# The first K and V blocks projected from x before its mean is taken off, with the mean put right at eviction

**Trace summary.** How to read it: one execution, slowest core, us unless ns; L and a number is a source line. 1 busy time by engine, 2 the same in 40 slices (tenths; PEclk the granted TensorE clock), 3 DMA queues, 4 the chain that set the end, 5 groups by cost and what they waited for, 6 DMA issues and landing times.

```text
span 3147.2 us, 64000 instructions; the slowest of 8 cores (3139.7 to 3147.2 us)
## 1 busy us (share of the span) xinstructions
PE 3070.1 (98%) x21584; PEld 1674.0 (53%) x21584; DVE 1803.3 (57%) x4159; ACT 1547.3 (49%) x3042; POOL 61.6 (2%) x120
## 2 busy tenths in 40 slices
PE   5799999999999999999999999999999999999999
PEld 4545555555555555555555555555444444444444
DVE  1567777777777777777777777787411111111111
ACT  0037767776777767776777777777400000000000
POOL 2000000000000000000000000000000000000000
PEclk9899999999999999999999999999999999999999
DMA  9721111111111111111111111117344444454442
GB/s 153 117 44 36 35 27 34 35 36 37 36 30 29 35 37 38 35 33 26 37 36 37 35 38 24 36 35 242 100 107 103 115 109 99 114 113 96 113 114 67
DMA packets 72603, 206.61 MB, mean 66 GB/s; under 512 B 8288, under 2 KB 24288, under 8 KB 61408
## 3 DMA queue, kind: packets, MB, share of 16 engines
q0 software_dynamic: 16704, 102.87, 19.3%
q1 hardware_dynamic: 55584, 99.65, 10.1%
HBM read 255.55 MB, written 49.81 MB: 97 GB/s over the span
## 4 chain that ended last, share of the span: by engine, by line
PE 93%; DMA 2%; DVE 2%; ACT 1%; issue 1%; another core or an unknown queue 1%; POOL 0%; DVEq 0%; ACTq 0%; POOLq 0%; SPq 0%
PE pp L340 41%; PE pp L447 27%; PE p_pt L401 8%; PE p_o L420 7%; PE ps L387 7%; PE pp L434 1%; DMA xn<-xC 1%; ACT ptt L530 1%; PE pg L301 0%; ACT pr L543 0%; DVE xn L621 0%; DMA wg<-Wblk 0%; DMA OTs<-ost 0%; PE prt L302 0%
## 5 line engine op out<-in xcount | busy, mean ns | idle before, releaser
L340 PE MATMUL pp<-xn,wg 128*128 128x512 bf16 x6144 | 1568.2, 381 | 19.6 <-DVE xn L621 10.0
L818 DVE TENSOR_REDUCE negm<-ps 128x1 f32<-128x1024 f32 (+7 forms) x768 | 701.2, 913 | 243.8 <-PE ps L387 189.9
L530 ACT COPY ptt<-p_pt 128x1024 bf16<-128x1024 bf16 (+7 forms) x768 | 585.7, 763 | 447.0 <-PE p_pt L401 443.5
L340 PEld LDWEIGHTS pp<-xn,wg 128*128 128x128 bf16 x6144 | 542.3, 98 | 421.1 <-issue 37.8
L447 PE MATMUL pp<-xn,wg 128*128 128x512 bf16 x2816 | 631.1, 379 | 0.5 <-ACT xn L558 0.4
L840 DVE TENSOR_TENSOR outst<-pp,ost 128x512 f32<-128x512 f32 x128 | 88.5, 691 | 703.4 <-PE pp L447 703.4
L543 ACT ACTIVATE pr<-ps,negm 128x1024 bf16<-128x1024 f32 (+7 forms) x512 | 479.3, 936 | 7.7 <-DVE negm L818 7.1
L577 ACT ACTIVATE ost<-pp 128x512 bf16<-128x512 f32 x120 | 71.6, 597 | 800.2 <-PE pp L434 800.1
L447 PEld LDWEIGHTS pp<-xn,wg 128*128 128x128 bf16 x2816 | 266.9, 98 | 321.7 <-issue 19.4
L401 PEld LDWEIGHTS p_pt<-const_sb,pr 128*128 128x128 bf16 x4352 | 302.0, 98 | 178.7 <-issue 18.3
L401 PE MATMUL p_pt<-const_sb,pr 128*128 128x128 bf16 x4352 | 368.3, 219 | 12.2 <-ACT ptt L530 8.4
(11 more groups left out here) (82 smaller groups left out, 1359.0 us busy)
## 6 DMA issues: line engine op xcount, KB each, us to landing
wg<-Wblk POOLq DMA_DIRECT2D x48, 1024.0 KB, 8.4
xs<-xT SPq DMA_DIRECT2D x128, 256.0 KB, 4.3
outT<-outst SPq DMA_DIRECT2D x128, 256.0 KB, 3.3
wg<-Wo_blk POOLq DMA_DIRECT2D x22, 1024.0 KB, 9.4
xn<-xC POOLq DMA_DIRECT2D x32, 512.0 KB, 68.9
OTs<-ost SPq DMA_DIRECT2D x124, 128.0 KB, 1.7
xn<-OTs SPq DMA_DIRECT2D x4, 3968.0 KB, 14.8
wgx<-Wo_blk POOLq DMA_DIRECT2D x10, 1024.0 KB, 9.5
```

Of the source, the lines that this page charges most:

```text
L340: mm = t.matmul(p_pr[p % 2][:], wg[o % 2][:, hb * 128:(hb + 1) * 128], xn[c][:, hb * TC:(hb + 1) * TC], start=(hb == 0), stop=(hb == NHB - 1))
L530: a.copy(ptt[s % NPT][:, 0:n], p_pt[:, 0:n]).then_inc(s_teva, 1)
L818: v.tensor_reduce(negm[:, k:k + 1], p_s[s % 2][:, 0:nb * 128], AX.X, ALU.max, negate=True).then_inc(s_max, 1)
```

**Old kernel.**

| what | before |
|---|---|
| time, median of 2 runs (lowest to highest) | 3149.14 us (3147.72 to 3150.55) |
| the profiled execution: its own time, and its span on the slowest core | 3149.05 us, 3147.2 us |
| spans of the 8 cores | 3139.7 to 3147.2 us |
| granted TensorE clock, mean of the 8 cores | 0.993 to 0.995 |
| PE, DVE, ACT busy, share of the span | 98%, 57%, 49% |
| PE busy in the first two of 40 equal slices (78.7 us each) | 5 and 7 tenths; 9 or more in all the rest |
| mean busy share of the 16 DMA engines in those slices | 9 and 7 tenths |

**Task.**

```python
xn = (x - mean(x)) / sqrt(var(x) + 1e-5)
q, k, v = xn @ Wq.T, xn @ Wk.T, xn @ Wv.T            # 4096 -> 4096, 1024, 1024
q, k = rope(q), rope(k)
s = softmax(causal(q @ k.T / sqrt(128))) @ v @ Wo.T
logits = xn @ Wr.T; gates = softmax(top2(logits))    # 4 experts
delta = sum_e gates_e * ((xn @ A_e.T) @ B_e.T) * 4   # rank 16
return x + s * silu(delta)
```

**Patch.**

- The start stage projects K and V of the first two blocks from x as loaded. With w the sum of the weights over the features, (x - m) W = x W - m w: `pe_weight_sums` computes w once for each of the two blocks (32 matmuls with one column), and `dve_evict_kv`, on VectorE instead of ScalarE, evicts PSUM plus `mbf` times w.
- TensorE's order in the start: a chunk's K and V eighths (`pe_kv`) are interleaved with the same chunk's sums instead of following its centering.
- `dve_center` runs in two halves after the evictions, once both projections of the chunk are done; the first users of the centered x are the Q units (o = 2), which wait for `s_xn` of their chunk.
- Block 0's weights have a buffer of their own, `wk`; block 1 stays in `wg[1]`, and block 2 goes to `wg[0]`, which is free from the start, so its load waits for nothing and is issued behind the last load of x. W0 is loaded after four eighths of x0 and W1 after all eight.
- V's transposes of the start go to the upper half of the `p_gm` bank. The last chunk's rank, gates and `mid` move from the start into the slots (40, 41 and 44), its deviation transpose to slot 34.
- Small buffers are laid out in another order; `wk` lies where K, V and query buffers of the attention lie later.

```diff
--- before.py
+++ after.py
...
@@ -219,8 +215,18 @@
             gmax = sb(p0, "gmax", [128, 4], F32)
             gsum = sb(p0, "gsum", [128, 4], F32)
             grec = sb(p0, "grec", [128, 4], F32)
-            gm = sb(p0, "gm", [128, 256], BF16)
+            wsum = sb(p0, "wsum", [128, 2], F32)
+            ones = sb(p0, "ones", [128, 128], BF16)
+            csum = sb(p0, "csum", [128, 68], F32)
+            ssq = sb(p0, "ssq", [128, 4], F32)
+            gsq = sb(p0, "gsq", [128, TC], F32)
+            aw = sb(p0, "aw", [128, NHB * NR], BF16)
+            wk = sb(p0, "wk", [128, 4096], BF16)
     kt, vt = [kt0, kt1], [vt0, vt1]
+
+    def weights(o):
+        return wk if o == 0 else wg[o % 2]
+
 
     with ExitStack() as p3:
         wgx = sb(p3, "wgx", [128, 4096], BF16)
...
@@ -277,7 +286,20 @@
         sem(n) for n in ("s_st", "s_dl", "s_sig", "s_gate", "s_mul", "s_out"))
 
     vt_at = {4 * p + 3 + 2: p for p in range(START - 1, NPU) if OBS[PU[p][0]][0] == "V"}
-    rstd_at, mid_at = 4 * START, 4 * START + 3
+    rstd_at, mid_at, gates_at = 4 * START + 2, 4 * START + 12, 4 * START + 8
+
+    def wait_evicted(e, p):
+
+        if p < START:
+            e.wait_ge(s_kv, p + 1)
+        else:
+            e.wait_ge(s_pev, p + 1 - START)
+
+    def wait_weights(e, o):
+        if o == 0:
+            e.wait_ge(d_wk, 16)
+        else:
+            e.wait_ge(d_w[o % 2], 16 * ((o + 1) // 2))
 
 
     def pe_column_sums(t):
@@ -286,6 +308,18 @@
         for hb in range(NHB):
             mm = t.matmul(p_cs[:, 0:68], ones[:], aw[:, hb * NR:hb * NR + 68], start=(hb == 0), stop=(hb == NHB - 1))
         mm.then_inc(s_cs, 1)
+
+    def pe_weight_sums(t, o):
+
+        if o == 0:
+            t.wait_ge(s_csum, 1)
+        else:
+            t.wait_ge(s_wsum, 1)
+        wait_weights(t, o)
+        for hb in range(NHB):
+            mm = t.matmul(p_cs[:, 0:1], weights(o)[:, hb * 128:(hb + 1) * 128], ones[:, 0:1],
+                          start=(hb == 0), stop=(hb == NHB - 1))
+        mm.then_inc(s_ws, 1)
 
     def pe_sums(t, c, eighths):
 
@@ -318,8 +352,7 @@
 
     def pe_mid(t, c):
         t.wait_ge(s_gm, c + 1)
-        if c >= 1:
-            t.wait_ge(s_mid2, 2 * c)
+        t.wait_ge(s_vev, c + 1)
         for b in range(4):
             mm = t.transpose(p_gm[0:64, b * 128:(b + 1) * 128], gm[:, b * 64:(b + 1) * 64], ident)
         mm.then_inc(s_gmt, 1)
@@ -328,47 +361,75 @@
         o, c = PU[p]
         if k == 0 and x == 0:
             if c == 0:
-                t.wait_ge(d_w[o % 2], 16 * (o // 2 + 1))
+                wait_weights(t, o)
             if p >= 2:
-                if OBS[PU[p - 2][0]][0] == "V":
+                if p - 2 >= START and OBS[PU[p - 2][0]][0] == "V":
                     t.wait_ge(s_vev, VT_CNT[p - 2])
                 else:
-                    t.wait_ge(s_pev, p - 1)
-        if p < START and o == 0:
-            t.wait_ge(s_xn, 8 * c + 2 * k + x + 1)
+                    wait_evicted(t, p - 2)
+            if p >= START and o == 2:
+                t.wait_ge(s_xn, 8 * (c + 1))
         for hb in range(8 * k + 4 * x, 8 * k + 4 * x + 4):
-            mm = t.matmul(p_pr[p % 2][:], wg[o % 2][:, hb * 128:(hb + 1) * 128], xn[c][:, hb * TC:(hb + 1) * TC],
+            mm = t.matmul(p_pr[p % 2][:], weights(o)[:, hb * 128:(hb + 1) * 128], xn[c][:, hb * TC:(hb + 1) * TC],
                           start=(hb == 0), stop=(hb == NHB - 1))
         if k == 3 and x == 1:
             mm.then_inc(s_proj, 1)
 
+    def v_psum(p):
+        return p_gm[:, TC:2 * TC] if p < START else p_v[p % 2]
+
     def pe_transpose_v(t, p):
-        t.wait_ge(s_pev, p + 1)
+        wait_evicted(t, p)
+        if START > p >= 2:
+            t.wait_ge(s_mid2, 2 * VT_CNT[p] - 2)
+        elif p < START:
+            t.wait_ge(s_wsum, 2)
         for b in range(4):
-            mm = t.transpose(p_v[p % 2][:, b * 128:(b + 1) * 128], qraw[p % 2][:, b * 128:(b + 1) * 128], ident)
+            mm = t.transpose(v_psum(p)[:, b * 128:(b + 1) * 128], qraw[p % 2][:, b * 128:(b + 1) * 128], ident)
         mm.then_inc(s_vt, 1)
+
+    def pe_kv(t, c, eighths):
+
+        for e in eighths:
+            pe_eighth(t, 2 * c, e // 2, e % 2)
+            pe_eighth(t, 2 * c + 1, e // 2, e % 2)
 
     def pe_start(t):
         pe_column_sums(t)
-        pe_sums(t, 0, range(8))
-        for c in range(NC):
-            pe_along(t, 2 * c)
-            for k in range(4):
-                pe_eighth(t, 2 * c, k, 0)
-                pe_eighth(t, 2 * c, k, 1)
-            if c >= 1:
-                pe_transpose_v(t, 2 * c - 1)
-            if c + 1 < NC:
-                pe_sums(t, c + 1, range(3))
-            for k in range(4):
-                pe_eighth(t, 2 * c + 1, k, 0)
-                pe_eighth(t, 2 * c + 1, k, 1)
-            if c + 1 < NC:
-                pe_sums(t, c + 1, range(3, 5))
-                pe_along(t, 2 * c + 1)
-                pe_sums(t, c + 1, range(5, 7))
-                pe_mid(t, c)
-                pe_sums(t, c + 1, range(7, 8))
+        pe_sums(t, 0, range(4))
+        pe_weight_sums(t, 0)
+        for e in range(4):
+            pe_eighth(t, 0, e // 2, e % 2)
+        for e in range(4, 8):
+            pe_sums(t, 0, [e])
+            pe_eighth(t, 0, e // 2, e % 2)
+        pe_weight_sums(t, 1)
+        for e in range(4):
+            pe_eighth(t, 1, e // 2, e % 2)
+        pe_along(t, 0)
+        for e in range(4, 8):
+            pe_eighth(t, 1, e // 2, e % 2)
+        for c in range(1, NC):
+            pe_sums(t, c, [0])
+            if c >= 2:
+                pe_along(t, 2 * c - 2)
+            pe_sums(t, c, [1])
+            pe_transpose_v(t, 2 * c - 1)
+            pe_sums(t, c, [2])
+            pe_kv(t, c, [0])
+            pe_sums(t, c, [3])
+            pe_kv(t, c, [1, 2])
+            pe_along(t, 2 * c - 1)
+            pe_sums(t, c, [4])
+            pe_kv(t, c, [3, 4])
+            pe_sums(t, c, [5])
+            pe_kv(t, c, [5])
+            pe_mid(t, c - 1)
+            pe_sums(t, c, [6])
+            pe_kv(t, c, [6])
+            pe_sums(t, c, [7])
+            pe_kv(t, c, [7])
+        pe_along(t, 2 * NC - 2)
 
     def pe_scores(t, s):
         h, i, b, nb, end = CHUNKS[s]
...
@@ -518,9 +579,8 @@
         for c in range(NC):
             act_mean(a, c)
             act_rstd(a, c)
-            act_evict_projection(a, 2 * c)
-            act_gate_exp(a, c)
-            act_evict_projection(a, 2 * c + 1)
+            if c + 1 < NC:
+                act_gate_exp(a, c)
 
     def act_evict_transposed(a, s):
         n = CHUNKS[s][3] * 128
@@ -581,6 +641,8 @@
         for sl in range(4 * START, END_SLOT):
             if sl % 4 == 0 and START < sl // 4 <= NPU:
                 act_evict_projection(a, sl // 4 - 1)
+            if sl == gates_at + 1:
+                act_gate_exp(a, NC - 1)
             for s in STEPS.get(sl, []):
                 if 0 <= s - T_LAG < NCHK and on_scalar(s - T_LAG):
                     act_evict_transposed(a, s - T_LAG)
@@ -602,6 +664,9 @@
         v.tensor_copy(identf[:], ident).then_inc(s_one, 1)
         v.wait_ge(s_cs, 1)
         v.tensor_copy(csum[:], p_cs[:, 0:68]).then_inc(s_csum, 1)
+        for o in (0, 1):
+            v.wait_ge(s_ws, o + 1)
+            v.tensor_copy(wsum[:, o:o + 1], p_cs[:, 0:1]).then_inc(s_wsum, 1)
 
     def dve_mean(v, c):
         v.wait_ge(s_sum, 8 * (c + 1))
@@ -612,12 +677,26 @@
         v.tensor_copy(bass.AP(wide, 0, [[TC, 128], [128, 4], [1, 128]]),
                       bass.AP(ncol, 0, [[4, 128], [1, 4], [0, 128]])).then_inc(s_wide, 1)
 
+    def dve_evict_kv(v, p):
+
+        o, c = PU[p]
+        v.wait_ge(s_mbf, c + 1)
+        v.wait_ge(s_wsum, 2)
+        v.wait_ge(s_proj, p + 1)
+        if c >= 1:
+            if OBS[o][0] == "V":
+                v.wait_ge(s_vt, VT_CNT[p - 2])
+            else:
+                v.wait_ge(s_rope, ROPE_CNT[p - 2])
+        v.scalar_tensor_tensor(qraw[p % 2][:], mbf[c % 2][:], wsum[:, o:o + 1], p_pr[p % 2][:],
+                               ALU.mult, ALU.add).then_inc(s_kv, 1)
+
     def dve_center(v, c, eighths):
         m_bc = bass.AP(mbf[c % 2], 0, [[TC, 128], [0, 4], [1, TC]])
         for q in eighths:
             x4 = bass.AP(xn[c], 4 * q * TC, [[NHB * TC, 128], [TC, 4], [1, TC]])
             if q == 0:
-                v.wait_ge(s_mbf, c + 1)
+                v.wait_ge(s_proj, 2 * c + 2)
             v.tensor_tensor(x4, x4, m_bc, ALU.add).then_inc(s_xn, 1)
 
     def dve_var(v, c):
...
@@ -686,8 +765,16 @@
             v.wait_ge(s_pv, 96 * (g - 1))
         if p < START:
             v.wait_ge(s_rstd, c + 1)
-        v.tensor_tensor(vt[g % 2][:, 4 * c:4 * c + 4, :], bass.AP(p_v[p % 2], 0, [[1024, 128], [128, 4], [1, 128]]),
+        v.tensor_tensor(vt[g % 2][:, 4 * c:4 * c + 4, :], bass.AP(p_gm if p < START else p_v[p % 2], TC if p < START else 0, [[1024, 128], [128, 4], [1, 128]]),
```

(65 more changed lines are left out.)

**Effect.** New time over old: 0.9921, so faster.

| | before | after |
|---|---|---|
| time, median | 3149.81 us | 3123.62 us |
| ratio of the times (95% interval) | | 0.9921 (0.991 to 0.9932) |
| spans of the 8 cores | 3139.7 to 3147.2 us | 3118.0 to 3121.4 us |
| PE busy in the first two of 40 slices | 5 and 7 tenths | 6 and 8 tenths |
| first scores of the attention, median of the 8 cores (lowest to highest) | 193.5 us (191.1 to 198.1) | 168.8 us (167.2 to 170.4) |

The account below looks back on a forecast made before the run. Everything behind the start was taken as bound by TensorE, so the start's gain passes on whole: 3149 - 30.5 + 5 = 3123 us, taken as 3122, range 3111 to 3135.

Parts of the forecast that it names:

- The start's gain passes to the end whole: The change acts on the first 180 us of 3147; everything behind is bound by TensorE and passes gain or loss on.
- 28 us for a chunk: TensorE's time per chunk in the start: sums 12.6 us, two projection units 13.8 us, plus transposes and short waits for VectorE.
- the last V at 145 us: End of the start's V projections: chunk 0's V ends near 61 us, then three chunks of 28 us.
- the first Q unit at 148.5: First projection behind K and V: waits 3 us for the mean and K's eviction, starts near 148.5 instead of 179.1 us.
- 30.5 us won at the first Q unit: Gain at the start of the first Q unit, near 148.5 us instead of 179.1, before some is given back.
- 3.5 of them by the third weight block's earlier load: Before, last V ended at 175.6 us and the third weight block landed at 179.1; after, it lands about 139 us.
- a chunk's projections wait for mean and centering: Cause named for the old start: each chunk's projections wait for its mean and its centering, 9.17 us on VectorE.
- 5 us given back by late VectorE work: Behind the last V, VectorE has statistics, centering, trig and K's rotation until about 166 us; 5 us of the gain lost.
- the third Q unit would stall 3 us: Behind the start's K and V: qraw stays taken until about 166 us, so the third Q unit stalls some 3 us.
- The 2 us for the router: Where the attention scores begin: the last router work lands there and costs 2 us more.

**Why the prediction was right.**

The forecast was 3122 us in a range of 3111 to 3135; the kernel takes 3123.62 us instead of 3149.81. The end and most of the way there held; three things within did not: the share of the third weight block's load, the size and place of what is given back, and a wait for the rotary tables that was not named. That the sum came out within 2 us is in part luck: on the slowest core the first Q unit (a unit is one projection of 32 matmuls over a chunk, and this one is the first behind the start's K and V) began 1.9 us earlier than forecast, and 2 us more were given back behind it. The "first scores" are the first matmul of the attention scores, where the start ends.

**The main cause.** K and V of a chunk no longer wait for the chunk's mean and for its centering on VectorE, so TensorE projects while the chunk is still being loaded. With the addition of the mean to x simply left out of the kernel before, and nothing else touched, the kernel gained 12.6 us (ratio 0.996, 0.9945 to 0.9975) and reached its first attention scores 13.4 us earlier. With the change in place but each chunk's sums ahead of its projections, so that they no longer wait for the mean but for the whole chunk, it took 3132 us: 9 of the 25 us come from filling the time under the loads. In the profile of the change PE is busy 28.0 us of the 28 from 61 to 89 us, with the DMA share at 1.03; before, it was busy 33.2 us of the 50 from 40 to 90 us, at a mean granted clock of 0.83. The fewer waits also left TensorE less time at half the granted clock before the first scores: 18.8 us instead of 34.1 in the median core. By an estimate that is at most 7.7 us of the gain, half of the difference, if TensorE was busy through all of it; no run prices it apart.

**The start's gain passes to the end whole.** Right but for 2 us. From the first scores to the end core 0 took 2949.1 us before and 2951.0 after.

**28 us for a chunk, the last V at 145 us, the first Q unit at 148.5.** Right within 2 us: 144 us and 146.6 us. The sum of 12.6 us for the Gram and router products and 13.8 us for two projections at 6.91 us each held because TensorE ran at the full granted clock (1.00 in all three chunks). The Trainium skill, "TensorE: Matmul & The Clock Gate", section "Wait — 56ns, not 53.3ns?", gives a start-to-start time of 215.7 ns for 512 columns at 2.4 GHz and 426.7 ns at 1.2 GHz. The traces agree: 32 matmuls in 6.91 us are 216 ns each, and behind a wait, on one core of the kernel before, matmuls started 427 ns apart at a granted clock of 0.50.

**30.5 us won at the first Q unit, 3.5 of them by the third weight block's earlier load.** The sum was near (32.8 us on the slowest core, 30.6 in the medians of the cores); the share of the buffer was not. The 3.5 us were the time from the last V unit's end, 175.6 us, to the block's landing at 179.1. The wait of 3.4 us for that block was one of core 0; other cores stood 0 to 2.8 us. With the buffer and the early load as the only change the kernel took 3144.4 to 3147.4 us against 3146.4 to 3149.7, a ratio of 0.9994 (0.9982 to 1.0007). A term read from the slowest core counts only as far as the next core allows. The Trainium skill's rule to issue a DMA early and wait on it late ("DMA: Bandwidth & Descriptors", section "Rules for kernel authors") is what this part of the change does; the run shows it worth next to nothing here, as the load had come nearly in time already: the median core stood about 1 us for it.

**What the prediction left out.** Before, VectorE stood 24.0 us for the rotary tables in chunk 0, ahead of the next chunk's mean. With the tables loaded in four pieces, the first ahead of the second half of the next chunk, and nothing else changed, that wait fell to 9.6 us and the kernel before gained 5.7 us (ratio 0.9982, 0.9969 to 0.9994). The prediction counted the new schedule from the end of its work, which needs no ledger of the old waits; so the total held without this item, and only its explanation, "a chunk's projections wait for mean and centering", was too narrow.

**5 us given back by late VectorE work.** Too small, and the place half wrong. Of the 32.8 us at the first Q unit the slowest core kept 25.8, so 7.0 were given back: 5.1 up to the first scores, 1.9 behind them; in the median core it was 6 and 2. The step said that the third Q unit would stall 3 us for the buffer that K's late rotation holds, and that router work would cost 2 us. The third unit did not stall. Instead the first one stood 4.2 us in its middle for the transpose of the deviation, which VectorE wrote behind half of the last chunk's centering (4.63 us), and 2 us more went at half the granted clock behind that wait. By this wait the first two Q units were already late, and the eviction of the first, held until K was rotated at 163.15 us and done at 163.85, came ahead of the third's start at 167.0 us. With the centering left out of the changed kernel the wait vanished and it took 3116.4 to 3117.4 us, 6 to 7 us less. The 2 us for the router were seen in size: 2951.0 instead of 2949.1 us behind the first scores, with a wait of 1.3 us for `mids`, the router's last product, in front of the first transposes of the attention; no run took the router's work out to show that it is the cause.

**Where the parts stand together.** From 193.5 us (first scores, median core, before), the own buffer gives 0.7 us, the tables 6.8 and the missing centering 13.4, each alone; all three in one give 18.6, 2.3 us less than their sum, so they overlap little. The change gives 24.7 with the centering kept: it starts the projections before the mean too, and pays some 6 us back for the centering that now stands ahead of the deviation. The one part that no run separated is the mean's own chain (transpose and ScalarE copy) from the interleaving; it stays in the difference.

**What to carry to other kernels.**

Where a matmul's input is shifted by something known only at the end of a reduction, project the raw input and put the shift right at eviction with a sum of the weights: the matmuls then run while the data arrive, and the vector engine's pass over the data can follow. Count what that pass then delays: whatever the next stage needs first (here the deviation, 0.42 us of work behind 4.6 us of centering) belongs ahead of it. No run tried that order, and the trace says that the deviation alone would not be enough: with its wait gone the third Q unit would start near 161 us (161.4 with the centering left out), but K's rotation, behind the centering too, lets the first unit's eviction end only at 163.85 us, so by an estimate about 3 of the 6 us would come back. And read a wait on all cores before pricing it; the slowest core's may be its own.

**What the runs showed of the hardware.**

The eight cores run the same program but reach the same instruction at different times while all load at once: the first scores came at 191.1 to 198.1 us before, and at 167.2 to 170.4 us with the change, while the path behind them differed by less than 2 us between cores (2948.6 to 2950.5 before). So on this kernel the spread of the cores is made in the start, and part of a gain can be that the slowest core is no longer so far behind: in the span of the slowest core the change won 25.8 us, in the median of the spans 22.5.

The length of a wait did not alone decide the clock behind it. In the kernel before, 8 matmuls took 3.45 us behind a wait of 2.36 us on core 3, and 1.89 us behind one of 2.80 us on core 7 (timeline of PE, core 3, then core 7):

```profile
176.30 3.45 PE L340 MATMUL pp<-xn,wg 128*128 128x512 bf16 x8 [2.36 <-DMA wg<-Wblk]
```

```profile
177.68 1.89 PE L340 MATMUL pp<-xn,wg 128*128 128x512 bf16 x8 [2.80 <-DMA wg<-Wblk]
```

The granted clock was 0.54 over the first of these stretches and 1.00 over the second. So the cost of a short wait can't be read from its length: on core 0 of the kernel with the change the wait of 4.22 us cost another 2 us in this way.
